# A four-layer cross-attention kernel: the subtraction of the maximum in two instructions, last outputs with tokens in rows, one order of keys for all layers, and the steps of every engine placed anew

**Profiler page.** How to read it: one execution, slowest core, us unless ns; L and a number is a source line. 1 busy time by engine, 2 the same in 40 slices (tenths; PEclk the granted TensorE clock), 3 DMA queues, 4 the chain that set the end, 5 groups by cost and what they waited for, 6 DMA issues and landing times.

```text
span 427.3 us, 6770 instructions
## 1 busy us (share of the span) xinstructions
PE 407.4 (95%) x2696; PEld 302.8 (71%) x2696; DVE 346.5 (81%) x395; ACT 250.2 (59%) x404; POOL 216.7 (51%) x175
## 2 busy tenths in 40 slices
PE   7999789899999999999998999999999999999996
PEld 4787666676756656764886677787587778878895
DVE  4866889898998997999788888988789889588732
ACT  4664665576637567777556666465565657544361
POOL 2634544484668645366372646619346556143720
PEclk9998999999999999999899999999999999999999
DMA  7331000300000000110120001021100000000002
GB/s 263 112 90 36 2 0 2 98 2 1 2 0 0 2 0 2 51 49 26 51 73 2 0 2 51 0 51 50 49 26 0 2 1 2 2 2 1 14 0 86
DMA packets 8662, 12.82 MB, mean 30 GB/s; under 512 B 926, under 2 KB 3435, under 8 KB 8632
## 3 DMA queue, kind: packets, MB, share of 16 engines
q1 hardware_dynamic: 8456, 12.02, 9.6%
q10 hardware_dynamic: 176, 0.39, 0.3%
HBM read 11.35 MB, written 1.05 MB: 29 GB/s over the span
## 4 chain that ended last, share of the span: by engine, by line
PE 74%; DVE 14%; issue 6%; POOL 3%; ACT 2%; DVEq 0%; POOLq 0%
PE ps L663 22%; PE ps L612 17%; PE ps L623 13%; PE ps L489 9%; PE ps L591 5%; DVE prob L913 4%; DVE mx L906 4%; PE ps L515 2%; POOL prob L1025 2%; DVE tot L920 2%; PE ps L436 1%; DVE m_lo L893 1%; PE ps L641 1%; PE ps L533 1%; DVE w_lo L873 1%
## 5 line engine op out<-in xcount | busy, mean ns | idle before, releaser
L663 PE MATMUL ps<-pT,vw 128*128 128x256 f32 (+3 forms) x320 | 113.8, 489 | 0.2 <-DVE xT L932 0.2
L762 ACT COPY pT<-ps 128x512 f32<-128x512 f32 x128 | 68.7, 589 | 58.1 <-PE ps L623 57.2
L913 DVE TENSOR_TENSOR prob<-ps,mx 128x1232 f32<-128x1232 f32 x64 | 92.3, 1442 | 7.8 <-PE ps L623 1.7
L906 DVE TENSOR_REDUCE mx<-ps 128x16 f32<-128x1232 f32 x64 | 92.2, 1440 | 5.7 <-PE ps L591 3.9
L920 DVE TENSOR_REDUCE tot<-prob 128x16 f32<-128x1232 f32 x64 | 91.0, 1421 | 1.8 <-ACT prob L778 1.8
L1023 POOL TENSOR_TENSOR rest<-prob,rec 128x208 f32<-128x208 f32 x48 | 26.5, 552 | 129.1 <-DVE rec L922 126.7
L1025 POOL TENSOR_TENSOR prob<-prob,rec 128x1024 f32<-128x1024 f32 x48 | 91.7, 1910 | 0.0
L623 PEld LDWEIGHTS ps<-vectors_sb,prob 128*128 128x128 f32 (+1 forms) x544 | 60.1, 140 | 20.6 <-issue 12.1
L623 PE MATMUL ps<-vectors_sb,prob 128*128 128x128 f32 (+1 forms) x544 | 71.7, 274 | 2.8 <-POOL prob L1025 1.3
L663 PEld LDWEIGHTS ps<-pT,vw 128*128 128x128 f32 (+1 forms) x320 | 56.3, 190 | 24.7 <-issue 21.5
L778 ACT ACTIVATE prob<-prob 128x1232 f32<-128x1232 f32 x48 | 58.9, 1242 | 14.6 <-DVE prob L913 14.5
(11 more groups left out here) (111 smaller groups left out, 534.3 us busy)
## 6 DMA issues: line engine op xcount, KB each, us to landing
w_sb<-in_w SPq DMA_DIRECT2D x36, 256.0 KB, 2.7
xT<-in_x SPq DMA_DIRECT2D x4, 256.0 KB, 5.7
out_x<-out_sb SPq DMA_DIRECT2D x8, 128.0 KB, 1.9
ctx_sb<-in_ctx ACTq DMA_DIRECT2D x1, 308.0 KB
w_sb<-in_w SPq DMA_DIRECT2D x2, 128.0 KB, 2.1
vectors_sb<-in_vectors SPq DMA_DIRECT2D x1, 205.5 KB, 3.9
pT<-in_ranks ACTq DMA_DIRECT2D x1, 70.1 KB
idx_sb<-in_idx SPq DMA_DIRECT2D x1, 4.8 KB
```

The source lines that it names most:

```text
L663: mm = nc.tensor.matmul(ps[:, OUT_BANK, 0:tiles * P], vw[0:rows, b, c], pT[0:rows, b % 2, c, j * P:(j + tiles) * P], start=(c == 0), stop= ...
L762: last = nc.scalar.copy(to[:, 4 * i:4 * i + 4], ps[:, bank + i].rearrange("p (c n) -> p c n", n=P))
L906: nc.vector.tensor_reduce(mx[:, t % RING], by_heads, AX.X, ALU.max).then_inc(s_max, 1)
L913: nc.vector.tensor_tensor(by_head(prob[:, t % RING]), by_heads, mx[:, t % RING].unsqueeze(2).to_broadcast([P, HEADS, KEYS]), ALU.subtract) ...
```

**Starting point.**

- time, median of 3 runs (lowest to highest): 427.09 us (426.92 to 430.29)
- the profiled execution: 429.35 us, span 427.3 us, mean granted clock 0.991
- TensorE matmuls, busy: 407.4 us (95%)
- VectorE, busy: 346.5 us (81%)
- ScalarE, busy: 250.2 us (59%)
- GpSimd, busy: 216.7 us (51%)
- VectorE in one tile: bias, maximum, subtraction, sums: 229, 1,440, 1,442, 1,421 ns
- chain that ended last: TensorE 74%, VectorE 14%, issue 6%, GpSimd 3%, ScalarE 2%

**Computes.**

```python
def layer(x, ctx, mask_A, mask_B, Wq, Wk, Wv, Wo, bo, idx_A, idx_B):      # layers 0, 2, 3
    q, k, v = heads(x @ Wq), heads(ctx @ Wk), heads(ctx @ Wv)
    logits = einsum('bhqd,bhkd->bhqk', q, k) * 64 ** -0.5
    col_bias[:, idx_A] = -20.0 * (1.0 - mask_A)[:, None]
    col_bias[:, idx_B] = -20.0 * (1.0 - mask_B)[:, None]
    probs = softmax(logits + col_bias, axis=-1)
    return merge(einsum('bhqk,bhkd->bhqd', probs, v)) @ Wo + bo + x

def normed_layer(x, ctx, wq, wk, wv, wo, norm_w):                          # layer 1
    xn = x * rsqrt(mean(x * x) + 1e-5) * norm_w
    probs = softmax(scores(xn @ wq, ctx @ wk) / sqrt(8), axis=-1)
    return x + merge(probs @ (ctx @ wv)) @ wo
```

**Patch.** The subtraction of the maximum is issued as two instructions, heads 0 to 6 and heads 7 to 15, each counted by the semaphore; in layers 0, 2 and 3 the next tile's scores wait for the first part before bank 0 and for the second before bank 1 (layer 1 waits for both). The marked keys of all layers are moved to the front by one common order, so the context is transposed once instead of four times, and the bias covers 12 places of each head instead of 4. In the last layer GpSimd adds the output bias to x, TensorE transposes that x (rows), ScalarE copies it, and the outputs are computed with the probabilities as weights, so they come out with tokens in rows, are added and stored without a transpose. The first four low parts of weights are made by VectorE, the load of the constants is issued two pieces later, and the lists of steps of all four engines are written anew.

```diff
-MARKED = 4
+
+MARKED = 4 * (LAYERS - 1)
...
+FIRST_HEADS = -(-512 // KEYS)
...
-SPLIT_BY_VECTOR = [(0, "wk", 1), (0, "wk", 3)]
+SPLIT_BY_VECTOR = [(0, "wk", i) for i in range(4)]
...
-    return [(t, 2) for t in range(0, TILES, 2)] if paired(l) else [(t, 4) for t in range(0, TILES, 4)]
+    if l == LAST:
+        return [(t, 2) for t in range(0, TILES - 2, 2)] + [(TILES - 2, 1), (TILES - 1, 1)]
+    return [(t, TPB) for t in range(0, TILES, TPB)]
+
+
+def out_bank(l, g):
+    return g - (len(outs(l)) - 2) if l == LAST and g >= len(outs(l)) - 2 else OUT_BANK
 
 
 
 def out_parts(l):
-    at = [0, 2, 5, 7, 10] if paired(l) else [0, 1, 2, 3, 5, 6, 7, 8, 10]
+    at = [0, 5, 10] if l == LAST else [0, 1, 2, 3, 5, 6, 7, 8, 10]
     return list(zip(at, at[1:]))
...
 TENSOR_ORDER = """
...
-scores3.14 turn3.20 out3.16 turn3.21 turn3.22 turn3.23 out3.17 out3.18 out3.19 scores3.15 out3.20 turn3.24 turn3.25
-out3.21 out3.22 turn3.26 out3.23 turn3.27 turn3.28 out3.24 out3.25 turn3.29 turn3.30 turn3.31 out3.26 out3.27 final3.1
-final3.2 out3.28 out3.29 out3.30 final3.3 out3.31 final3.4 final3.5 final3.6 final3.7
...
+rows3.3 out3.23 turn3.27 turn3.28 turn3.29 out3.24 out3.25 turn3.30 turn3.31 out3.26 out3.27 out3.28 out3.29 out3.30
+out3.31
...
 VECTOR_ORDER = """
+split0.wk0 sides0.0 split0.wk1 ctx0.0 split0.wk2 split0.wk3 k0.0 marks0.0 k0.1 k0.2 m0.0 k0.3 m0.1 m0.2 m0.3 m0.4 m0.5
...
-            sp.dma_start(vectors_sb[:], vectors).then_inc(s_const, 16)
             for n, (l, name, i) in enumerate(PIECES):
+                if n == 2:
+                    sp.dma_start(vectors_sb[:], vectors).then_inc(s_const, 16)
...
                 bank = take("ctx", l, 0)
-                if l == 0:
-                    pe.wait_ge(s_order, 1)
-                    pe.wait_ge(s_ctx, 16)
+                pe.wait_ge(s_order, 1)
+                pe.wait_ge(s_ctx, 16)
                 for kc in range(KC):
                     for b in range(BATCH):
-                        at = place(l, b) * KEYS
-                        mm = nc.tensor.transpose(ps[:, bank + kc, at:at + KEYS], ctx_sb[:, b, kc * P:(kc + 1) * P], order[:, l])
+                        at = place(b) * KEYS
+                        mm = nc.tensor.transpose(ps[:, bank + kc, at:at + KEYS], ctx_sb[:, b, kc * P:(kc + 1) * P], order[:])
                     mm.then_inc(s_full, 1)
-                if l == 0:
-                    keep_warm(1)
+                keep_warm(1)
...
-                pe.wait_ge(s_shift, l * TILES + t)
+                pe.wait_ge(s_shift, 2 * (l * TILES + t))
...
-                if l * TILES + t >= 1:
-                    pe.wait_ge(s_shift, l * TILES + t)
                 hi, lo = xT_hi[:, b, j * P:(j + 1) * P], xT_lo[:, b, j * P:(j + 1) * P]
-                at_batch = l % 2 + place(l, b)
+                at_batch = l % 2 + place(b)
                 flat_hi, flat_lo = (m_[:, at_batch].rearrange("p h k -> p (h k)") for m_ in (m_hi, m_lo))
                 for bank, (at, n) in enumerate(SCORE_COLS):
+                    if l * TILES + t >= 1 and bank < 2:
+                        pe.wait_ge(s_shift, 2 * (l * TILES + t) - 1 + bank)
...
             def output(l, n):
+                if l == LAST:
+                    return last_output(l, *divmod(n, len(out_parts(l))))
                 parts = out_parts(l)
-                g, part = n // len(parts), n % len(parts)
-                t, tiles = outs(l)[g]
-                b, j = t // TPB, t % TPB
+                b, part = divmod(n, len(parts))
                 if part == 0:
-                    pe.wait_ge(s_act, max(BY_ACT["turn", l, 2 * (t + tiles) - 1, 0], BY_ACT["vw", l, b, 0]))
-                    if nth("residual", l, g) >= 2:
-                        pe.wait_ge(s_resid, nth("residual", l, g) - 1)
+                    pe.wait_ge(s_act, max(BY_ACT["turn", l, 2 * (TPB * b + TPB) - 1, 0], BY_ACT["vw", l, b, 0]))
+                    if nth("residual", l, b) >= 2:
+                        pe.wait_ge(s_resid, nth("residual", l, b) - 1)
                 if parts[part][1] == NCHUNK:
                     pe.wait_ge(s_act, BY_ACT["turned", l, 0, 0])
                 for c in range(*parts[part]):
                     rows = CHUNKS[c][1]
-                    mm = nc.tensor.matmul(ps[:, OUT_BANK, 0:tiles * P], vw[0:rows, b, c],
-                                          pT[0:rows, b % 2, c, j * P:(j + tiles) * P],
+                    mm = nc.tensor.matmul(ps[:, OUT_BANK], vw[0:rows, b, c], pT[0:rows, b % 2, c],
                                           start=(c == 0), stop=(c == NCHUNK - 1))
                 if part == len(parts) - 1:
                     mm.then_inc(s_out, 1)
+
+            def last_output(l, t, part):
+
+                b, j = divmod(t, TPB)
+                g = [i for i, (first, n) in enumerate(outs(l)) if first <= t < first + n][0]
+                first, tiles = outs(l)[g]
+                if part == 0:
+                    pe.wait_ge(s_act, max(BY_ACT["turn", l, 2 * t, 0], BY_ACT["vw", l, b, 0]))
+                    if t == first and out_bank(l, g) == OUT_BANK:
+                        pe.wait_ge(s_resid, nth("residual", l, g) - 1)
+                    elif t == first:
+                        pe.wait_ge(s_shift, 2 * LAYERS * TILES)
+                else:
+                    pe.wait_ge(s_act, max(BY_ACT["turn", l, 2 * t + 1, 0], BY_ACT["turned", l, 0, 0]))
+                for c in range(*out_parts(l)[part]):
+                    rows = CHUNKS[c][1]
+                    mm = nc.tensor.matmul(ps[:, out_bank(l, g), (t - first) * C:(t - first + 1) * C],
+                                          pT[0:rows, b % 2, c, j * P:(j + 1) * P], vw[0:rows, b, c],
+                                          start=(c == 0), stop=(c == NCHUNK - 1))
+                if part == 1 and t == first + tiles - 1:
+                    mm.then_inc(s_out, 1)
...
+            def rows_of_x(l, b):
+
+                bank = take("rows", l, b)
+                pe.wait_ge(s_based, b + 1)
+                for j in range(TPB):
+                    mm = nc.tensor.transpose(ps[:, bank, j * C:(j + 1) * C], xT[:, b, j * P:(j + 1) * P], ident_sb)
+                mm.then_inc(s_full, 1)
...
-            def final(l, g):
-                bank = slot_banks("final", l, g)
-                act.wait_ge(s_full, FULL["final", l, g, 0])
-                nc.scalar.copy(out_sb[:, g], ps[:, bank, 0:2 * C]).then_inc(s_act, 1)
+            def rows_of_x(l, b):
+                bank = slot_banks("rows", l, b)
+                act.wait_ge(s_full, FULL["rows", l, b, 0])
+                nc.scalar.copy(out_sb[:, TPB * b:TPB * (b + 1)].rearrange("p t c -> p (t c)"), ps[:, bank]).then_inc(s_act, 1)
...
-            nc.vector.tensor_tensor(rank[:, 0], ps[0:KEYS, SETUP_BANK, 0:LAYERS], marked, ALU.mult)
-            chain(nc.vector.scalar_tensor_tensor(rank[:, 1], ps[0:KEYS, SETUP_BANK, LAYERS:2 * LAYERS], key_sb[:, 0:1], plain,
-                                                 ALU.add, ALU.mult))
-            chain(nc.vector.tensor_tensor(rank[:, 2], rank[:, 0], rank[:, 1], ALU.add))
-            for l in range(LAYERS):
-                last = nc.vector.tensor_scalar(order[:, l], keys_sb, rank[:, 2, l:l + 1], None, ALU.is_equal)
-            last.then_inc(s_order, 1)
-            dve.wait_ge(s_order, 1)
-            for side, of_side in enumerate((in_a, in_b)):
-                last = nc.vector.tensor_tensor(sides[:, :, side], order[:, :, 0:MARKED],
-                                               of_side.unsqueeze(2).to_broadcast([KEYS, LAYERS, MARKED]), ALU.mult)
-            last.then_inc(s_sides, 1)
-            dve.wait_ge(s_const, 16)
-
-            chain(nc.vector.tensor_scalar(side_bias[:], mask_sb, 1.0, SUPPRESS * HDIM ** 0.5, ALU.subtract, ALU.mult))
+            nc.vector.tensor_tensor(rank[:, 0:1], ps[0:KEYS, SETUP_BANK, 0:1], marked, ALU.mult)
+            chain(nc.vector.scalar_tensor_tensor(rank[:, 1:2], ps[0:KEYS, SETUP_BANK, 1:2], key_sb[:, 0:1], plain, ALU.add, ALU.mult))
+            chain(nc.vector.tensor_tensor(rank[:, 2:3], rank[:, 0:1], rank[:, 1:2], ALU.add))
+            nc.vector.tensor_scalar(order[:], keys_sb, rank[:, 2:3], None, ALU.is_equal).then_inc(s_order, 1)
+
...
-                nc.vector.tensor_tensor(by_head(prob[:, t % RING]), by_heads,
-                                        mx[:, t % RING].unsqueeze(2).to_broadcast([P, HEADS, KEYS]), ALU.subtract
-                                        ).then_inc(s_shift, 1)
+
+                for heads in (slice(0, FIRST_HEADS), slice(FIRST_HEADS, HEADS)):
+                    number = heads.stop - heads.start
+                    nc.vector.tensor_tensor(by_head(prob[:, t % RING])[:, heads], by_heads[:, heads],
+                                            mx[:, t % RING, heads].unsqueeze(2).to_broadcast([P, number, KEYS]), ALU.subtract
+                                            ).then_inc(s_shift, 1)
...
+                if l == LAST:
+                    t, tiles = outs(l)[g]
```

(110 more changed lines are left out.)

155 lines of the change are left out of this document (66 added, 89 removed).

**Outcome.** The edit saved 3.0% of the run time.

The changed kernel took 415.23 us, the median of 4 runs (413.50 to 415.44), beside 427.0 us before (4 runs). The ratio is 0.970 with a 95% interval of 0.964 to 0.976: 3% faster; the medians are 11.8 us apart. The profiled execution has a span of 413.7 us. Its mean granted clock was 0.996; the run at 1.000 had a span of 411.7 us. Runs of the kernel before at 1.000 have spans of 423.7 to 424.9 us, so at equal clock the gain is 12 to 13 us.

The account below looks back on a forecast made before the run. The prediction took layer 0's serial loop over the one score buffer as the limit, bound by VectorE once cut. Its terms, 4 + 2 + 1 + 1.6 + 1.5 - 1 = 9 us, gave 418 us, 411 to 424.5 in 8 of 10 cases.

Parts of the forecast that it names:

- the earlier start: Score loop: cutting the subtraction lets first-bank scores begin about 0.8 us earlier, covering VectorE's 0.44 us of idleness.
- the last outputs: Last layer: same columns streamed, twice the instructions, half as wide, a weight load per 128; 1 us lost to imperfect hiding.
- The turn: Layer 0's loop over the score buffer: 5.33 us a tile becomes 5.08 us, bound by VectorE.
- the second instruction: Subtraction on VectorE: issuing it in two adds some 0.06 us a turn.
- the wider bias: Bias on VectorE: 12 places instead of 4 add about 0.13 us a turn.
- The forecast's ceiling: TensorE: a change that moves steps wins at most its 19.9 idle us and the work that it removes.
- Layer 0: Loop over the score buffer: 0.25 us less a turn over 16 tiles, 4 us won.
- The join of layers 1 and 2: Between layers 1 and 2, where TensorE idles 4.9 of 50 us: 2 us won.
- three transposed contexts less: Context transposes: three fewer at 0.55 us each, 1.6 us won.
- The start: Kernel start: VectorE alone makes the first low parts and there is one order of keys; 1 us won.
- The end: After the last output: transposes and copies leave the path, 1.5 us won.
- The other side: VectorE gets about 10 us more, last outputs' weight loads unhidden (10 us): about 432 us; slower by over 1%: 0.04.

**Why the prediction was right: the cut of a loop, with its bound and the sizes of other steps missed.**

The prediction named 418 us (411 to 424.5) and 415.2 us was measured.

**Main cause.** One set of score banks made scores, bias, maximum and subtraction a closed loop of 5.33 us a tile, in which TensorE and VectorE waited for each other. The subtraction in two instructions lets the next tile's scores begin during the second. With the subtraction put back in one instruction and all else of the change kept, the kernel took 427.3 us (ratio 0.997 to the kernel before, against 0.970 with the cut): the cut, on top of the rest, is worth 2.7 of the 3.0%. The prediction put the earlier start at 0.8 us as half of 1,442 ns, which would be 0.72; the second part has 9 of 16 heads, 0.81 us.

**It needed the rest of the change.** The subtraction in two, put into the kernel before with its old lists, took 424.06 us, 0.9% less. TensorE executes its list in order. Where the old list filled the old turn, the turn stayed as long: the first seven of layer 3 took 5.25 to 5.50 us, with TensorE busy for all of them. The gains do not add: 0.9% for the cut alone and 0.3% for all the rest alone, 3.0% together. That of the rest it is the new lists that let the cut work is argued from these turns; the lists were not run apart from the order of keys and the last outputs.

**The turn was forecast at 5.08 us as bound by VectorE; it was 5.07 us (median of layer 0), and bound by TensorE.** The costs were right: 0.06 us for the second instruction and 0.13 us for the wider bias, both as measured. The bound was not. With the bias over 4 places again, VectorE 5.6 us less busy, the kernel took 414.21 us, the same. With 0.23 us more of TensorE's work in each of 48 tiles it took 425.3 us; at equal clock the span grew by 11.1 us, all of it (48 x 0.23 us is 11.0). With the subtraction in one, the same shorter bias took the span from 423.9 to 420.8 us. The Trainium skill, Perfetto Trace Analysis, section "Identifying the Most-Contended Engine", says that matmul busy time is not a good measure of how close TensorE is to its roofline, because matmuls are pipelined. The trace agrees in that the figure misleads: two kernels with the same 2,832 matmuls at the same mean clock showed 405.0 and 400.4 us busy, the one whose TensorE waits in each turn the more. The forecast's ceiling (idle time plus work removed, 19.9 + 1.6 us) is therefore too low by what waits are hidden in busy time, though the 13.6 us won stayed under it.

**Layer 0 was forecast to give 4 us and gave 6.0 us in the profiles, about 4 us at equal clock.** The old trace has a turn of 8.00 us at its third tile where most others have 5.3 to 5.4; in the changed one it is 5.13 us. Much of the excess is a fall of TensorE's clock: the scores' passes of 512 columns start 0.43 us apart in it instead of 0.23, and the granted clock is 0.50 from 37 to 40 us. In the kernel with the cut alone, which has no fall there, the turn is 6.46 us. A fall costs 1.5 to 2 us, so 4 to 4.5 us are left for the change.

**Layers 2 and 3 were left out of the sum: a term put at nothing without a reason.** They run the same loop, and gave 3.1 and 2.2 us. The subtraction put back in one instruction takes 3.8 and 2.4 us from these two stretches, so this gain is the cut's. The prediction had read these waits as another stage's: it gave all 4.9 us in which TensorE idles between 200 and 250 us of the old trace to the join of layers 1 and 2. Of these, 1.3 us lie in the join, which ends at 209.75 us, and 3.6 us in the turns of layer 2.

**The join of layers 1 and 2 was forecast at 2 us and three transposed contexts less at 1.6 us; the join was sized too large.** Layer 1 with its join gave 2.5 us in the profiles, also with the subtraction in one (2.75 us), so the cut has no part in it. But the old profile has its second fall of the clock there (0.82 over 200 to 209.75 us) and neither new one has; that accounts for 1.5 to 2 us, which leaves 0.5 to 1.3 us. One of the three transposed contexts lay in this stretch, the others in those of layers 0 and 2, so 2.5 us had been forecast for it. What of the rest is the context and what the lists was not measured apart.

**The start was forecast to win 1 us and lost 2.4 us in the profile, about 0.7 us at equal clock.** This step failed in its sign. The clock of 0.94 that the prediction took for the start's, over 16 to 40 us, is that of layer 0's third tile; up to the first maximum the old start had 1.00. The order of keys is indeed ready sooner and VectorE makes its first low parts in 0.68 us each where they took 1.69 us, but ScalarE's new list puts the split of the fifth piece of weights before the copy of the context. Its load landed at 9.12 us, TensorE waited 2.7 us where it had waited 0.7, and in this profile the granted clock then fell to 0.64 over 4 us. A profile with the same list, no fall and the short bias, 0.13 us less, reached the first maximum at 28.32 us instead of 30.14, against 27.72 before. With the copy two pieces earlier it came at 27.27 us and the kernel took 412.9 us.

**That the sum came near is in part luck.** At equal clock the start and the join were taken some 3 us too good, and layers 2 and 3 with the end some 6 us too low. Half of the second error is hidden by the first; the sum gave 9 us, and 12 to 13 us were won at equal clock (11.8 us by the medians).

**The end was forecast to win 1.5 us and won 2.3 us**; the last outputs were forecast to lose 1 us to weight loads. A tile's outputs in rows take 2.23 us (20 passes of 128 columns) where the 10 passes of 256 columns took 2.16 us, which is 1.1 us over 16 tiles. From the last output to the end of the kernel it is now 2.4 us. The rows of the changed kernel's chain at the end (start us, us, what):

```profile
403.51 1.09 PE ps L617 x10
404.61 6.71 PE ps L677 x60
411.32 0.03 issue
411.35 0.02 DVEq L942
411.37 0.04 issue
411.42 0.29 DVE out_sb L944
```

60 passes in 6.71 us are 0.112 us each, and one addition of 0.29 us stands between the last of them and the store, where transposes and copies stood.

**The other side**, unhidden weight loads and a VectorE overloaded by 10 us, did not come. The cut and the wider bias did add 10 us to VectorE, but it got 3.7 us more in all, mostly because the contexts' low parts and the last copies left it. The loads were hidden: 60 passes of 128 columns, each with new weights, took 0.112 us each.

**What to carry to other kernels.**

Where one buffer closes a loop through two engines, let the producer start on the part that is already free, and place anew what the producer's list puts between two turns: the cut alone and the rest alone each gave under 1% here, both 3%. To find which engine binds after that, add or remove a known amount of work on one engine; busy shares of 97% and 85% did not tell it as plainly as 11 us of added passes that all showed. In an in-order list an early step must not stand behind a load that comes late, as the wait costs once for itself and may cost again in the clock. Before two profiles are compared by stage, look where the clock fell in each: here two falls in the old profile and one in the new moved 1.5 to 2 us each between stages.

**What the runs showed of the hardware.**

A fall of the granted clock comes or not from run to run, for the same kernel. The changed kernel's runs had a mean clock of 1.000 (413.50 us) or 0.996 (415.19 to 415.44 us), and a variant with the same start split in the same way (413.22 and 413.47 against 414.94 and 415.23 us). One fall costs 1.5 to 2 us here. The variant without TensorE's wait of 2.7 us at the start had none in four runs. A long wait is not needed: in the kernel before the clock was 0.50 over 37 to 40 us after TensorE had been busy for 2.15 of the 3 us before, with one wait of 0.85 us. Nor does a wait always bring a fall: a variant waited 1.75 us at the start and kept 1.00.

VectorE's splits of weights (two inputs in SBUF) took 1,690 ns each while GpSimd ran the same operation beside it, and 685 ns in the changed kernel, where GpSimd's piece has ended but for 0.1 us. A row that joins two of them shows less than twice that, as they overlap. Kernel before, timelines of VectorE and of GpSimd:

```profile
9.89 3.31 DVE L873 TENSOR_TENSOR w_lo<-w_sb,w_hi 128x512 fp32r<-128x512 f32 x2
```

```profile
9.67 2.98 POOL L953 TENSOR_TENSOR w_lo<-w_sb,w_hi 128x512 fp32r<-128x512 f32 x2 [0.95 <-ACT w_hi L698]
```

and the changed kernel, VectorE:

```profile
11.09 1.28 DVE L884 TENSOR_TENSOR w_lo<-w_sb,w_hi 128x512 fp32r<-128x512 f32 x2
```

The Trainium skill, SBUF — State Buffer, section "SBUF: two separate sides", says that a VectorE instruction with two SBUF inputs and a GpSimd instruction that reads SBUF take turns at one shared pair of ports, each holding it to its end. These rows agree: 1.69 us is VectorE's 0.68 us and 1.0 us more, within the 1.27 us that one of GpSimd's takes alone.
